# Four expert layers: chunks ahead of the router, norms and transposes by halves, an output row per batch spread by a matrix of ones

## The edit

- Layers 1, 2 and 3 have 2, 5 and 3 chunks ahead (before 0, 4, 3), of which 2, 4 and 3 (`early`) come before the weights; their weight halves have buffers of their own, and ScalarE makes the high halves of the early chunks before the router's exponential. GpSimd makes their low halves and then waits for `wrep`; it multiplies nothing any more. VectorE scales the stored silu, then multiplies with the stored up product.
- In layer 2's router the choice of kept experts becomes part of the ranks, all on VectorE.
- Transposes, the logits and layer 2's projections go by halves of the tokens; the norm of the first half is applied before the last pair of batches is added. The last chunk's gate and up products go ahead of the chunk before's down products, and ScalarE copies yT by halves.
- Layer 0: x is loaded behind three pairs of context tiles, the row is computed for all batches at once and spread by a matrix of ones and zeros.

```diff
-FFN1 = Ffn("l1", "n4", 8, 2, 8)
-FFN2 = Ffn("l2", "n6", 32, 8, 24, ahead=4)
-FFN3 = Ffn("l3", "n8", 32, 2, 4, gated=False, ahead=3)
+FFN1 = Ffn("l1", "n4", 8, 2, 8, ahead=2, early=2)
+FFN2 = Ffn("l2", "n6", 32, 8, 24, ahead=5, early=4)
+FFN3 = Ffn("l3", "n8", 32, 2, 4, gated=False, ahead=3, early=3)
...
+TURN_AT = {"n5": (5, 7, 1, 3), "n7": (4, 5, 6, 7)}
...
+        spread = yT[0:B, 0, :].rearrange("p (b q) -> p b q", b=B)
+        row8 = yT[0:B, 1, 0:D]
...
-                if u == 2:
+                if u == 6:
                     load("in_x", x[:, :, :], d["x"].rearrange("b q d -> q b d"))
...
                     pool.tensor_tensor(xlo[:, m, :], xnT[:, m, :], xhi[:, m, :], ALU.subtract).then_inc(sem("xlo"), 1)
-                if not f.ahead:
-                    f.loop(pool, step, 1)
-                    return
-                step(1, 1)
-                for c in range(f.ahead):
-                    if f.gated:
-                        gated_products(f, c)
-                    if c + 2 <= min(f.ahead, f.C - 1):
-                        step(c + 2, c % 2)
-                    if f is FFN2 and c == 1:
-                        weights_that_stay()
+                for c in range(1, f.early):
+                    step(c, c % 2)
+                if f.early:
+                    pool.wait_ge(sem("r_wrep"), n + 1)
+                for c in range(max(f.early, 1), min(f.ahead + 1, f.C)):
+                    step(c, c % 2)
                 f.loop(pool, step, f.ahead + 1)
...
+            pool.wait_ge(sem("xnT"), xnT_count("n7") - 2)
+            for b in range(2):
+                stage_queries("l3a", xnT, b, b)
...
                         act.activation(sg[hf][:, :], ps[:, 2 * hf, 0:HT], ACT.Silu).then_inc(sem("ffn_silu"), 1)
-                    second_weights(f)
-                for c in range(f.ahead):
+                    for n in (2, 3):
+                        act.wait_ge(sem(f"out_a{n}"), 64)
+                    next_weights(f, 1)
+                for c in range(f.early):
                     store(f, c)
                     if r == "l2r" and c == 0:
                         act.wait_ge(sem("l2r_secT"), 1)
                         for j in range(2):
                             act.activation(secT[:, j * HT:(j + 1) * HT], ps[:, 5 + j, 0:HT], ACT.Copy).then_inc(sem("l2r_secT_sb"), 1)
+                if f.ahead:
+                    for c in range(f.early, min(f.ahead + 1, f.C)):
+                        next_weights(f, c)
                 for j in range(2):
                     act.wait_ge(sem("r_wT"), ROUTERS.index(r) * B + 4 * (j + 1))
                     act.activation(Wb[:, j * HT:(j + 1) * HT], ps[:, 5 + j, 0:HT], ACT.Copy)\
                         .then_inc(sem("w_ready"), 1)
...
-            def second_weights(f):
+            def next_weights(f, c):
                 for part in range(2):
-                    weights_high(f, (1, 16), 1, part)
+                    weights_high(f, (c, 16 * (c // 2 + 1)), c % 2, part)
+
+            def early_weights(f):
+                for c in range(1, f.early):
+                    next_weights(f, c)
...
                 for hf in range(2):
                     act.wait_ge(sem(f.name + "_gu_done"), 2 * c + hf + 1)
-                    t = stored[f.index][2 * c + hf]
+                    n = 2 * c + hf
                     if f.gated:
-                        act.activation(t, ps[:, 2 * hf + 1, 0:HT], ACT.Copy)
-                        if c:
-                            act.wait_ge(sem("ffn_stored"), 2 * c + hf - 1)
-                        act.activation(sg[hf][:, :], ps[:, 2 * hf, 0:HT], ACT.Silu).then_inc(sem("ffn_silu"), 1)
+                        act.activation(stored[f.index][2 * n + 1], ps[:, 2 * hf + 1, 0:HT], ACT.Copy)
+                        act.activation(stored[f.index][2 * n], ps[:, 2 * hf, 0:HT], ACT.Silu).then_inc(sem("ffn_silu"), 1)
                     else:
-                        act.activation(t, ps[:, 2 * hf, 0:HT], ACT.Copy).then_inc(sem("ffn_silu"), 1)
-                if c + 2 <= min(f.ahead, f.C - 1):
-                    for part in range(2):
-                        weights_high(f, (c + 2, 16 * (c // 2 + 2)), c % 2, part)
+                        act.activation(stored[f.index][n], ps[:, 2 * hf, 0:HT], ACT.Copy).then_inc(sem("ffn_silu"), 1)
...
-                for m in range(DM):
-                    act.wait_ge(sem(f.name + "_down_done"), 2 * f.C)
-                    act.activation(yT[:, m, 0:HT], ps[:, 4 + 2 * m, 0:HT], ACT.Copy).then_inc(sem("ffn_yT"), 1)
+                for hf in range(2):
+                    act.wait_ge(sem(f.name + "_down_done"), 2 * f.C - 1 + hf)
+                    for m in range(DM):
+                        act.activation(yT[:, m, hf * HT:(hf + 1) * HT], ps[:, 4 + 2 * m + hf, 0:HT], ACT.Copy)\
+                            .then_inc(sem("ffn_yT"), 1)
...
             pe.wait_ge(sem("s1_ready"), 2)
+            for m in range(DM):
+                last = mm(ps[0:B, 6, 0:D], s1[:, m, :], woutT[:, m, :], m == 0, m == DM - 1)
+            last.then_inc(sem("s1_done"), 1)
+            pe.wait_ge(sem("s1_ready"), 3)
             for b in range(B):
-                for m in range(DM):
-                    last = mm(ps[0:Q, b // 2, (b % 2) * D:(b % 2) * D + D], s1r[:, m, b, :], woutT[:, m, :], False, m == DM - 1, skip_group_check=True)
+                last = mm(ps[0:Q, b // 2, (b % 2) * D:(b % 2) * D + D], spread[:, b, :], row8, False, True, skip_group_check=True)
                 if b % 2:
                     last.then_inc(sem("summed"), 1)
...
+            def transposes(name, j):
+                at = TURN_AT.get(name, (0, 1, 2, 3))
+                for b in range(4 * j, 4 * j + 4):
...
             def router(name, r, f, n):
-                pe.wait_ge(sem("xnT"), xnT_count(name))
                 for b in range(B):
+                    if b % 4 == 0:
+                        transposes(name, b // 4)
+                        pe.wait_ge(sem("xnT"), xnT_count(name) - 2 + b // 2)
                     for m in range(DM):
                         last = mm(ps[0:Q, 4, b * f.E:(b + 1) * f.E], xnT[:, m, b * Q:(b + 1) * Q], gate[n][:, m, :], m == 0, m == DM - 1)
...
                     gu(c, k, 0)
+                    if isinstance(c, int) and c == f.C - 1:
+                        gu(c, k, 1)
+                        for hf in range(2):
+                            down(c - 1, 1 - k, hf, c == 1)
+                        return
                     for hf in range(2):
                         if hf:
                             gu(c, k, 1)
...
+                def both(c):
                     gu(c, c % 2, 0)
                     if r == "l2r" and c == 1:
                         similar()
                     gu(c, c % 2, 1)
+
+                if not f.ahead:
+                    step(0, 0)
+                for c in range(f.early):
+                    both(c)
                 weight_rows(r)
-                if f.ahead:
-                    for hf in range(2):
-                        gu(f.ahead, f.ahead % 2, hf)
+                for c in range(f.early, f.ahead):
+                    both(c)
+                if f.early == f.ahead and f.ahead:
+                    both(f.ahead)
                 pe.wait_ge(sem("w_ready"), w_count(r))
...
                         down(c, c % 2, hf, c == 0)
+                    if c == 0 and f.early < f.ahead:
+                        both(f.ahead)
                 f.loop(pe, step, f.ahead + 1)
...
+                    if b % 4 == 0:
+                        pe.wait_ge(sem("ffn_yT"), 4 * f.index + 2 + b // 2)
...
             pe.wait_ge(sem("in_qkv"), 48)
-            for w in range(2):
-                for e in range(DM):
-                    for hf in range(2):
+            for hf in range(2):
+                transposes("n5", hf)
+                pe.wait_ge(sem("xnT"), xnT_count("n5") - 2 + 2 * hf)
+                for w in range(2):
+                    for e in range(DM):
                         for m in range(DM):
                             last = mm(ps[:, 4 * w + 2 * e + hf, 0:HT], wqkv[:, w, m, e * 128:e * 128 + 128],
                                       xnT[:, m, hf * HT:(hf + 1) * HT], m == 0, m == DM - 1)
-                last.then_inc(sem("l2_proj"), 1)
+                    last.then_inc(sem("l2_proj"), 1)
...
                 scores(0, 0, 1)
+                if aside is not None:
+                    aside()
...
-            transposes("n7")
-            pe.wait_ge(sem("xnT"), xnT_count("n7"))
-            single("l3a", False)
-            transposes("n8")
+            transposes("n7", 0)
+            single("l3a", False, lambda: transposes("n7", 1))
...
-                if u == 4:
+                if u == 9:
...
-                if u == 7:
+                if u == 12:
...
             for m in range(DM):
-                link(dve.tensor_scalar(s1[:, m, :], ps[:, 7, m * B:(m + 1) * B], cb[:, m:m + 1], None, ALU.add))
```

(121 more changed lines are left out.)

69 lines of the change are left out of this document (13 added, 56 removed).

## The program it belongs to

```python
x = x + xattn0(ln(x), ctx)   # decayed sum over ctx -> one row per batch, then a norm
x = x + ffn0(ln(x))          # 16 experts, top 4, and a shared one
x = x + xattn1(ln(x), ctx)   # 16 heads, causal softmax
x = x + ffn1(ln(x))          # 8 experts, top 2, low-rank parts merged into the weights
x = x + xattn2(ln(x), ctx, mask)  # one head, new keys and values for the tokens
x = x + ffn2(ln(x))          # 32 experts, top 8
x = x + xattn3(ln(x), ctx, bk_mask)
x = x + ffn3(ln(x))          # 32 experts, top 2, no gate inside

# ffn2's router: the last 4 of the 8 may be moved to one of the first 4
sim_cand = sim[sec[:, :, None], prim[:, None, :]]; best_sim = sim_cand.max(-1)
new_sec = where(best_sim < 0.5, sec, prim[sim_cand.argmax(-1)])
combine = sum(one_hot(concat(prim, new_sec)) * routing_weights)
y += silu(g) * u @ down_e.T * combine[:, e]      # for every expert e
```

## Where the time went without the edit

| what | before |
|---|---|
| median of 3 runs | 1161.68 us (1157.91 to 1161.9) |
| profiled execution, its own time | 1153.92 us |
| its span | 1152.2 us |
| TensorE busy | 1007.6 us (87%) |
| VectorE busy | 804.5 us (70%) |
| ScalarE busy | 520.7 us (45%) |
| GpSimd busy | 304.7 us (26%) |
| granted TensorE clock, mean | 0.945 |

### One profiled run, no edit

How to read it: one execution, slowest core, us unless ns; L and a number is a source line. 1 busy time by engine, 2 the same in 40 slices (tenths; PEclk the granted TensorE clock), 3 DMA queues, 4 the chain that set the end, 5 groups by cost and what they waited for, 6 DMA issues and landing times.

```text
span 1152.2 us, 25777 instructions
## 1 busy us (share of the span) xinstructions
PE 1007.6 (87%) x8924; PEld 806.4 (70%) x8924; DVE 804.5 (70%) x1453; ACT 520.7 (45%) x1202; POOL 304.7 (26%) x460
## 2 busy tenths in 40 slices
PE   0498999996998999999988979998689999699986
PEld 0287999996566667776778855666679999456575
DVE  6997787887877788888835554443956555587744
ACT  1046656662466677777744312322434444233332
POOL 1124333332322343233333210003713233101030
PEclk9998999998599999999979989997989999899979
DMA  9656677761288699888511706981101215087400
GB/s 311 214 178 161 195 225 213 197 194 41 39 156 157 140 179 189 166 166 178 100 43 45 222 31 228 328 280 31 42 15 55 68 55 188 21 308 280 152 19 28
DMA packets 54867, 168.16 MB, mean 146 GB/s; under 512 B 10849, under 2 KB 29567, under 8 KB 49695
## 3 DMA queue, kind: packets, MB, share of 16 engines
q1 hardware_dynamic: 54816, 167.50, 53.3%
HBM read 145.77 MB, written 21.71 MB: 145 GB/s over the span
## 4 chain that ended last, share of the span: by engine, by line
PE 73%; DVE 15%; issue 4%; POOL 4%; ACT 2%; DMA 1%; SPq 0%; DVEq 0%; POOLq 0%; ACTq 0%
PE ps L1003 69%; POOL sb_wlo L571 3%; DVE sb_mx L1736 2%; PE ps L1334 2%; DVE sb_hlo L1617 1%; DMA sb_arena<-in_ctxP 1%; DVE sb_sg L1594 1%; DVE sb_stat L1382 1%; DVE sb_xnT L1435 1%; ACT sb_sg L833 1%; DVE sb_x L1666 1%; PE ps L1048 1%; PE ps L1170 1%; DVE sb_arena L1568 1%; POOL sb_rstd L559 0%
## 5 line engine op out<-in xcount | busy, mean ns | idle before, releaser
L1736 DVE TENSOR_REDUCE sb_mx<-ps 100x1 f32<-100x482 f32 x384 | 228.4, 652 | 41.3 <-PE ps L1003 34.5
L571 POOL TENSOR_TENSOR sb_wlo<-sb_wraw,sb_whi 128x512 fp32r<-128x512 f32 (+1 forms) x115 | 132.2, 1152 | 267.2 <-DVE sb_hlo L1617 189.2
L1003 PE MATMUL ps<-sb_arena 128*100 128x256 f32 (+10 forms) x660 | 188.7, 434 | 6.2 <-DVE sb_arena L1784 3.7
L1003 PE MATMUL ps<-sb_xhi,sb_whi 128*128 128x400 f32 x472 | 171.6, 364 | 8.2 <-DVE sb_hb L1601 3.0
L1003 PE MATMUL ps<-sb_xlo,sb_whi 128*128 128x400 f32 x472 | 168.3, 357 | 0.0
L1003 PE MATMUL ps<-sb_xhi,sb_wlo 128*128 128x400 f32 x472 | 167.4, 355 | 0.0
L1003 PEld LDWEIGHTS ps<-sb_arena 128*100 128x100 f32 (+4 forms) x660 | 106.8, 170 | 79.4 <-issue 52.4
L1003 PE MATMUL ps<-sb_tail,sb_arena 97*128 97x100 bf16 (+3 forms) x2304 | 135.3, 225 | 3.9 <-issue 3.8
L1003 PEld LDWEIGHTS ps<-sb_tail,sb_arena 97*128 97x128 bf16 (+3 forms) x2304 | 106.3, 101 | 39.7 <-issue 24.6
L1594 DVE TENSOR_TENSOR sb_sg<-sb_sg,sb_Wb 128x400 f32<-128x400 f32 x100 | 65.0, 650 | 98.7 <-ACT sb_sg L833 95.5
L833 ACT ACTIVATE sb_sg<-ps 128x400 f32<-128x400 f32 x102 | 51.6, 505 | 159.4 <-PE ps L1003 159.4
(11 more groups left out here) (224 smaller groups left out, 1694.5 us busy)
## 6 DMA issues: line engine op xcount, KB each, us to landing
sb_arena<-in_ctxB SPq DMA_DIRECT2D x16, 1536.0 KB, 10.7
sb_arena<-in_ctxT SPq DMA_DIRECT2D x16, 1444.0 KB, 10.0
sb_wraw<-in_l_w SPq DMA_DIRECT2D x49, 384.0 KB, 3.1
sb_arena<-parts SPq DMA_DIRECT2D x32, 541.5 KB, 6.1
parts<-sb_arena SPq DMA_DIRECT2D x52, 270.8 KB, 3.9
sb_arena<-in_ctxP SPq DMA_DIRECT2D x18, 722.0 KB, 13.2
sb_arena<-in_ctxA SPq DMA_DIRECT2D x24, 512.0 KB, 8.7
sb_arena<-parts SPq DMA_DIRECT2D x32, 361.0 KB, 7.3
```

The source lines that it names most:

```text
L571: pool.tensor_tensor(halves_of(f, c, k, part, down_lo, wlo), wraw[k][:, a:z], halves_of(f, c, k, part, down_hi, whi), ALU.subtract).then_i ...
L1003: return pe.matmul(o, l, r, start=start, stop=stop, **kw)
L1736: dve.tensor_reduce(mx[:, h % GRP, j:j + 1], ps[0:Q, j, 0:AW], AX.X, ALU.max).then_inc(sem("l1_amax"), 1)
```

## On the chip

The edit saved 1.2% of the run time.

| what | before | after |
|---|---|---|
| median | 1160.62 us (1157.91 to 1161.9, 4 runs) | 1146.70 us (1143.88 to 1148.14, 4 runs) |
| ratio of the times, 95% interval | | 0.988 (0.9852 to 0.9909) |
| profiled execution, its own time | 1153.92 us | 1145.72 us |
| its span | 1152.2 us | 1144.0 us |

A forecast was written before the change was run, and what follows sets the result against it. TensorE, busy for 87% of the span, was taken as the bound, so only its waits could shrink. The terms -6 -5 -9 +1 = -19 on 1161.68 gave about 1142.5 us, range 1133 to 1151.

The forecast's parts named there:

- the three transitions: Expert loop ends into the next attention: last chunk's products first, yT copied by halves, norms by halves; -9 us in all.
- Layer 2's router, forecast −6: Layer 2's wait for spread weights: 10 us less on VectorE, about 4 us given back by a later exponential; net -6.
- The late exponential of layer 2: Layer 2's router: three chunks' high halves come before the exponential, which should slip by about 4 us from 803.97.
- Layer 0, forecast +1: Layer 0 gains little, about -2 from its front; splitting the transposes costs +3.
- a shorter front: Layer 0's start gets shorter, but the merge weights land only near 63 us; about -2 us.
- the split transposes: Half of the 4.56 us of logits comes ahead of the second half's tokens; +3 us.
- Layers 1 and 3's routers, forecast −5: Layer 1's 3.0 us first-product wait covered, most remaining spread-weight waits gone in layer 3; -5 together, with early first-half logits.
- The way to a slower kernel that was named: Serial halves cost 3 us in every layer, late exponential undoes the router gain, rest worth nothing: about 1174 us; slower 0.02.

## Review

### Why the prediction was right in its total and wrong in its parts

The forecast was 1142.5 us, 19 less than 1161.68; measured were 1146.7, 13.9 less than 1160.62. The direction and the largest piece were right. That the forecast time came within 4.2 us of the measured one is in part luck, for errors in opposite directions partly cancelled: layer 2 was worth more, the three transitions from an expert network to the next attention and layer 0 less. The main cause of the gain is that GpSimd no longer holds VectorE up in layer 2's router; with GpSimd's load put back there, 7.9 of the 13.9 us are lost.

**Layer 2's router, forecast −6, is the main cause and was undersized.** The forecast took 10 us off VectorE's choice of experts and gave 4 back for an exponential that comes later. Between the transposes into layer 2's router and those of its result the traces show 197.30 us before and 185.53 after, 11.8 less: 10.1 less idle time of TensorE, and 1.6 less busy time at a granted clock of 0.96 instead of 0.93, a gain that the forecast, which looked at waits alone, did not price. TensorE's wait for the spread weights, the part that the forecast priced, fell by 10.0, from 12.8 to 2.8 us. That GpSimd's load did most of it was tested: with GpSimd given as many unused products and sums there, and VectorE's and TensorE's programs left as changed, the kernel took 1154.63 us, the stage 193.45, and the wait was back at 10.6 us. VectorE's chain from the exponential to the spread weights fell from 35.06 to 22.57 us, 12.5 less, and was at 30.4 with the load put back. The traces show why: with GpSimd idle a step on 1024 elements took 1.23 us where it had taken up to 3.01, and the step on 32 elements of 6.01 us had lain under six GpSimd steps back to back (828.21 to 834.09). This agrees with the Trainium skill, page "SBUF — State Buffer", section "Who interferes with whom": the port pair that VectorE shares with GpSimd is an exclusive lock. By the same section of the Trainium skill a VectorE step with two inputs in SBUF contends with a GpSimd step that reads SBUF; the trace agrees, for under the added sums the step on 256 elements grew from 0.42 to 2.62 us while a step with an input in PSUM stayed at 1.29. The rest of the stage's 11.8 us was read from the waits and not tested: a 2.7 us wait for the last `xn` and 1.1 us for `yT` are gone, and 1.8 us for the tokens' low halves, 1.7 us for the copies of the first products and 1.0 us more for the turned tokens came.

**The late exponential of layer 2, forecast at 4 us given back, slipped about as said and cost less.** It started 4.6 us later, 1.2 of which the stage had entered later. With it put ahead of ScalarE's high half of the fourth chunk it came 5.1 us earlier, and the stage gained only 1.5 to 2.4 us: GpSimd's low halves then lay under VectorE's choice and took 1.9 us of it back, and a 0.8 us wait for TensorE came in.

**"For the three transitions I estimate −9 in all" is the step that failed.** The estimate held that a new order in the last chunk, a result copied by halves and norms by halves take waits away. They did: the 4.6 us in which matmuls waited for the result `yT` are gone, the waits for the normed tokens `xn` fell from 19.9 to 7.5, and from a result's transposes to the next norm's it was 5.9 to 6.0 us instead of 7.45. But other waits grew: for the turned tokens from 5.9 to 12.8 us, for their low halves from 0.8 to 8.0. And in layer 3's attention halving moved a wait instead of removing it. The first scores started 10.9 us behind the `yT` transposes instead of 12.7, while VectorE's program holds a wait for all turned tokens ahead of the mask. The second half's transposes now stand behind the first scores on TensorE, so VectorE idled 7.86 us and then built the mask with TensorE waiting, where before the mask was ready (1001.76) soon after the first scores had begun. VectorE's last mask step and TensorE's first scores, both of the kernel before:

```profile
1000.81 0.95 DVE L1781 TENSOR_SCALAR sb_arena<-sb_arena 100x1444 f32<-100x1444 f32 x1
```

```profile
1000.96 7.04 PE L1003 MATMUL ps<-sb_arena 128*100 128x512 f32 x12 [2.02 <-POOL sb_arena L675]
```

Attention 3 took 118.10 us instead of 113.32, 4.8 longer where 3 less were an equal share of the forecast. With the mask built ahead of that wait it took 111.50, and the kernel 1141.39 us. So 6.6 us lie in that order: 5.0 of wait and 1.6 in matmuls at a granted clock of 0.75 (1.00 without the idle). In attention 2 the same halving came to −0.2 us, within the spread of runs; attention 1 differs by 6 us between runs of the same code and tells nothing.

**Layer 0, forecast +1 (−2 for a shorter front, +3 for the split transposes), lost 4.9 us up to its first gate product** (99.30 against 94.42). The rest of the layer gave back 2.6, so that 2.3 us were lost up to the result's transposes. The split was priced about right: from the first transposes to that product it took 12.3 us instead of 8.9, and with both transposes put back ahead of the logits 8.9 again; the product came 3.85 us earlier and the kernel took 1141.97 us. The front gave +1.5 instead of −2: the first merges (products of 128x256 ahead of the transposes) started 1.4 us earlier (63.35 against 64.71), but the merges took 23.65 us instead of 20.83. Their first eight matmuls ran at half pace, which cost 1.8 us, and 0.7 us went to a later wait; the little that is left stays open. The half pace points to the lower of TensorE's two clock levels: in the changed kernel the trace's first clock record, at full clock, begins at 67.06 us, and there the pace doubles; in the kernel before it begins at 59.45 us, ahead of the merges.

**Layers 1 and 3's routers, forecast −5** (a second chunk ahead of the weights in layer 1, and no more wait for the spread weights in layer 3). Layer 3's stage gave 2.5 us. Layer 1's gave nothing that can be read (75.18 against 74.59, and 73.45 to 74.98 in other runs): the 3.0 us wait for the first product is gone, but waits of 2.2 us for a low half of the weights and 1.9 us for the tokens' low half came in its place.

The way to a slower kernel that was named was 3 us lost by the serial halves in every layer. Longer waits for turned tokens and their low halves came in all four expert layers (2.6 us together in layer 0, 4.9, 2.8 and 2.8 in layers 1 to 3). In layers 1 to 3 they took the place of waits of 3.5, 2.7 and 2.7 us for the last `xn`; layer 0 had no such wait to lose, and there alone a loss can be read.

### What to carry to other kernels

Where VectorE's chain is what TensorE waits for, look at what GpSimd runs beside it: a VectorE step that takes many times the time of its like (here 6.01 us on 32 elements) is held up, and GpSimd's work is then no free help. When a transfer or a transpose is split in halves, go through every engine's program for waits on the whole of it; one that stood ahead of other work (here the mask) turned scores that start 1.8 us sooner into an attention 4.8 us longer. A wait on TensorE can cost more than its length (here 1.6 us on top of 5.0): look at the granted clock of the matmuls behind it. Ahead of a trace's first clock record the profile counts the clock as 1.00; there, go by the pace of like matmuls.

### What the runs showed of the hardware that was not expected

- A VectorE step of 100x32, with both inputs in SBUF, took 6.01 us under six GpSimd steps of about 1 us each: it did not get its turn between them. The Trainium skill, "SBUF — State Buffer", section "Who interferes with whom", has the engine that comes second wait for the whole instruction of the first; here the wait outlasted several instructions. In the kernel with unused sums one of 100x256 took 2.62 us under sums that ran back to back.
- Layer 0's first merges ran at half pace, though the profile's stretch 63.30:66.90 has a granted clock of 1.00. That figure rests on no record: the trace's first clock record begins at 67.06 us, and time without a record is counted as full clock. Timeline of TensorE in the changed kernel:

```profile
65.22 1.06 PE L1001 MATMUL ps<-sb_arena 128*128 128x256 f32 x2
66.07 1.06 PE L1001 MATMUL ps<-sb_arena,sb_awmat 128*128 128x256 f32 x2
...
67.43 0.59 PE L1001 MATMUL ps<-sb_arena,sb_awmat 128*128 128x256 f32 x2
67.86 0.59 PE L1001 MATMUL ps<-sb_arena 128*128 128x256 f32 x2
```

  Groups of two start 0.85 us apart and then 0.43. The matmuls' pace doubles within 0.3 us of the first clock record in all six traces: at 66.8 to 68.6 us in the five with the change, and in the kernel before at 59.45 us, where the matmuls of the front went from one each 0.43 us to one each 0.22. So the first merges ran at the lower of the two clock levels (1.2 GHz); this is worked out from the pace, not read from a record. Why the clock rose some 8 us later was not tested. From its start at 44 us up to the merges TensorE waited 1.8 us, once, before the change, and 2.2, 0.5, 0.5 and 1.1 us with it.
- The program's first 670 us differ by 5 us and more between runs of the same code (attention 1 took 308.93 to 315.00 us), so effects of a few us are better read from their own stage than from the whole time.
